# An eight-core two-layer decoder: the first layer's loads, weight folds and quantisation put in another order, with gamma and beta spread by a product

### What does this kernel compute?

```python
# x: (4, 256, 256) float32; ctx: (4, 256, 64); all weights are float32
x = x + linear_attention(layernorm(x), w_q, w_k, w_v, w_o, gate, M, z)     # first layer
def cross(p, ctx):                                                        # first layer
    kv  = ctx @ W_k.T + b_k
    sim = (p @ kv) @ kv.T * 256 ** -0.5
    sim = (sim - mean(sim)) * rsqrt(var(sim) + 1e-6) * gamma + beta
    return softmax(sim)
x = x + cross(layernorm(x), ctx)
def ternary(x, weight):                                                   # first layer
    w_scale = maximum(mean(abs(weight)), 1e-6)
    w_quant = clip(round(weight / w_scale), -1, 1)
    a_scale = clip(max(abs(x), axis=-1), 1e-8, None)
    x_quant = clip(round(x * 127 / a_scale), -127, 127)
    return (x_quant @ w_quant.T) * w_scale * a_scale / 127
x = x + ternary(layernorm(x), weight)
x = x + slot_attention(layernorm(x), Wq, Wk, Wv, Wg, Ws, Wo, g_norm)      # second layer
x = x + latent_attention(layernorm(x), ctx, Wq, w_kc_q, w_kc_kv, W_qr, W_kr, Wo)
x = x + experts(layernorm(x), ...)                                        # 16 routed, 2 shared
```

### Which lines change?

Everything up to the second layer's projections is put in another order.

- Loads: gamma and beta come as one row each, not spread over 128 partitions by the DMA; a product with ones spreads them in PSUM (`gb`), and ScalarE copies them out. The fold weights are no longer loaded group by group: query weights of two groups at a time (`fq0`, `fq2`), output weights by group, with the slot attention's `ws`, `wq`, `wk` ahead of the third group and the fourth behind `wg`. The ternary weights `wf` come behind the first fold loads.
- VectorE: the sum of absolute ternary weights no longer stands ahead of the first eviction (`evac_ht(0, OWN)`) but behind the second one; the ternary weights are rounded after `quantize(OWN)`; the own tile's attention output is finished before that of the other tile; the quantised layer norms 3 and 5 become `centre`, which subtracts the mean and takes the maximum, with the inverse root taken into the scale.
- TensorE: the folds are named one by one at other places; `ft2` and `fw2` move from between `cy1` and `ht41` to behind `k1`; `fw3` and `ft3` move from the slot attention to around `ht71`, in place of ten warm products; other warm products are added.
- Two late buffers take the room of earlier ones, since the last fold weights stay longer.

```diff
-    fold_order = ["fw0", "fa0", "fw1", "fb0", "fb1", "ft0", "fa2", "ft1", "fb2", "fb3", "fw2", "ft2", "fw3", "ft3"]
-    FOLDS_AFTER = {"ml1": 1, "ax0": 1, "ht11": 1, "ht20": 2, "bo0": 1, "bs0": 4, "cy1": 2, "hv1": 1, "ot1": 1}
...
+    order = ["ht00", "ht01", "aq", "ak", "av", "kv", "at", "ml1", "ml0", "gb", "ao1", "ax1", "fa0", "ao0", "ax0", "fb0", "fb1",
+             "ht11", "bo1", "bs1", "wsum", "ft0", "ht20", "fw0", "bo0", "bs0", "ft1", "fw1", "tq1", "cy1", "fa2", "fb2",
+             "fb3"]
+    D_ORDER = ["ht41", "so0", "so1", "q0", "tq0", "q1", "cy0", "k0", "k1", "ft2", "fw2", "ht60", "et0", "et1", "sp0", "sp1",
...
-               "g2", "bt2", "bt3", "v2", "g3", "o0", "o1", "v3", "hv1", "fw3", "o2", "o3", "ot0", "ot1",
-               "ft3", "dx", "ot2", "ot3"]
+               "g2", "bt2", "bt3", "v2", "g3", "o0", "o1", "v3", "hv1", "o2", "o3", "ot0", "ot1",
+               "dx", "ot2", "ot3"]
-    WARM_HT = [0, 0, 0, 0, 1, 0, 0, 10, 10]
+    WARM_HT = [0, 0, 0, 0, 0, 0, 0, 0, 10]
-    order += ["ht71", "qe0", "qe1"]
+    order += ["ft3", "ht71", "fw3", "qe0", "qe1"]
...
-        OT = carve(H, P)
-        JUNK = carve(2, 512)
+        OT = GS.rearrange("p a b -> p (a b)").rearrange("p (h t) -> p h t", h=H)
+        JUNK = KT.rearrange("p a b -> p (a b)").rearrange("p (a b) -> p a b", a=2)
# loads
+            load(SIM[0:1, 0, :], t["gamma"].partition_broadcast(1), "gb")
+            load(SIM[0:1, 1, :], t["beta"].partition_broadcast(1), "gb")
...
+            fold_queries(0, ())
+            fold_outputs(0, [("const", 16)])
             load(wf, t["ffn_w"], "c")
-            load(gamma, t["gamma"].partition_broadcast(P), "gb")
-            load(beta, t["beta"].partition_broadcast(P), "gb")
-            landed = [("aw", 16), ("gb", 32)]
...
-            group((WS, t["ws"], "ws"), (WQ, t["wq"], "wq"), after=landed[4:5])
+            fold_outputs(1, [("ao", 16)])
+            fold_queries(2, [("fq0", 32)])
+            group((WS, t["ws"], "ws"), after=[("fold0", 16)])
+            group((WQ, t["wq"], "wq"), after=[("fold1", 16)])
+            group((WK, t["wk"], "wk"), after=[("fq2", 32)])
+            fold_outputs(2, [("ws", 16)])
...
+            fold_outputs(3, [("wg1", 16)])
# TensorE
-            keep_warm("ht00", 13)
+            keep_warm("ht00", 17)
...
-            pe.wait_ge(s["wabs_ready"], 1)
-            pb = fill("wsum")
-            full(pe.matmul(pb[:, 0:1], ones, col[:, 0:1], start=True, stop=True), "wsum")
             evac("aq")
...
+            values_in(OWN)
+            values_in(0)
+            pe.wait_ge(loaded["gb"], 32)
+            pb = fill("gb")
+            full(pe.matmul(pb, ones[0:1, :], SIM[0:1].rearrange("p a b -> p (a b)"), start=True, stop=True), "gb")
+            attended_T(OWN)
+            keep_warm("ax1", 2)
+            attention_out(OWN)
+            fold("fa0")
+            attended_T(0)
+            keep_warm("ax0", 1)
+            attention_out(0)
+            fold("fb0")
+            keep_warm("ht11", 3)
             transpose_h(1)
...
+            fold("ft1")
+            fold("fw1")
+            keep_warm("tq1", 6)
...
             ternary_T(OWN)
+            keep_warm("cy1", 2)
             ternary(OWN)
-            after("cy1")
+            fold("fa2")
+            keep_warm("fb2", 4)
+            fold("fb2")
+            keep_warm("ht41", 6)
             transpose_h(4)
# VectorE
             layer_norm(0)
-            dve.wait_ge(loaded["c"], 16)
-            own.mark(dve.tensor_reduce(col[:, 0:1], wf, AX.XY, ALU.add, apply_absolute_value=True), s["wabs_ready"], 1)
             evac_ht(0, OWN)
...
             normalize(1)
+            evac_ht(1, OWN)
+            dve.wait_ge(loaded["c"], 16)
+            own.mark(dve.tensor_reduce(col[:, 0:1], wf, AX.XY, ALU.add, apply_absolute_value=True), s["wabs_ready"], 1)
             statistics((0,), rows)
...
+            def centre(n):
+                own.settle()
+                own.step(dve.tensor_scalar(HN[:, n, :], X[:, n, :], mv[:, n, 0:1], None, ALU.subtract))
+                own.settle()
+                own.step(dve.tensor_reduce(col[:, 12 + n:13 + n], HN[:, n, :], AX.X, ALU.max, apply_absolute_value=True))
...
             similarity_max(OWN)
+            weight_scales()
             attended(OWN)
             statistics((OWN,), rows)
+            centre(OWN)
             statistics((0,), sim)
-            normalize(3)
             quantize(OWN)
+            ternary_weights()
             inverse_root((0,), EPS_SIM)
```

More of the change, by code:

```diff
@@ L199, in decoder_kernel @@
         beta = carve(D)
+        gamma_at = at_col[0] - 2 * D
         amin = carve(2 * D)
@@ L213, in decoder_kernel @@
         FOLD3 = carve(H, 2 * D + DC)
-        late_folds_at = at_col[0] - HG * (2 * D + DC)
+        late_folds_at = at_col[0] + 2 * HG * (2 * D + DC)
         at_col[0] = 0
@@ L260, in decoder_kernel @@
         LOADS = ["x", "const", "aw", "ao", "kv", "c", "gb", "gnorm", "rope", "ws", "wk", "wq", "wo", "router", "fout"]
-        LOADS += [f"fold{g}" for g in range(GROUPS)] + [f"{w}{g}" for w in ("wv", "wg") for g in range(GROUPS)]
+        LOADS += ["fq0", "fq2"] + [f"fold{g}" for g in range(GROUPS)] + [f"{w}{g}" for w in ("wv", "wg") for g in range(GROUPS)]
         LOADS += [f"fin{g}" for g in range(4)]
@@ L275, in decoder_kernel @@
         quarter = lambda j: slice(j * 512, (j + 1) * 512)
-        LN_TILES = {0: (0, 1), 1: (OWN,), 2: (0,), 3: (OWN,), 4: (OWN,), 5: (0,), 6: (0,), 7: (OWN,), 8: (OWN,)}
+        LN_TILES = {0: (0, 1), 1: (OWN,), 2: (0,), 4: (OWN,), 6: (0,), 7: (OWN,), 8: (OWN,)}
         def h_count(k, n):
@@ L301, in _, with fold_queries, fold_outputs @@
             load(AO_W, t["attn_out"], "ao")
-            load(wf, t["ffn_w"], "c")
-            load(gamma, t["gamma"].partition_broadcast(P), "gb")
-            load(beta, t["beta"].partition_broadcast(P), "gb")
-            landed = [("aw", 16), ("gb", 32)]
[L306 to L311, removed]
-            group((WS, t["ws"], "ws"), (WQ, t["wq"], "wq"), after=landed[4:5])
-            group((WK, t["wk"], "wk"), (rin_T, t["rope_T"], "rope"), (rin_n, t["rope_n"], "rope"), after=landed[5:6])
+            load(SIM[0:1, 0, :], t["gamma"].partition_broadcast(1), "gb")
+            load(SIM[0:1, 1, :], t["beta"].partition_broadcast(1), "gb")
+            def fold_queries(g, after):
+                group((FOLD1[:, 2 * g:2 * g + 4], t["fold_rope"][:, 2 * g:2 * g + 4], f"fq{g}"),
+                      (FOLDQ[:, HG * g:HG * (g + 2)], t["fold_q"][:, HG * g:HG * (g + 2)], f"fq{g}"), after=after)
+            def fold_outputs(g, after):
+                heads = slice(HG * g, HG * (g + 1))
+                group((FOLD3[:, heads], t["fold_out"][:, heads], f"fold{g}"), after=after)
+            fold_queries(0, ())
+            fold_outputs(0, [("const", 16)])
+            load(wf, t["ffn_w"], "c")
+            fold_outputs(1, [("ao", 16)])
[4 more added lines that the diff above has]
+            fold_outputs(2, [("ws", 16)])
+            group((rin_T, t["rope_T"], "rope"), (rin_n, t["rope_n"], "rope"), after=[("wq", 16)])
             for n, (w, src) in enumerate(((WV, "wv"), (WG, "wg"))):
@@ L316, in _ @@
                     group((w[:, g], t[src][:, g], f"{src}{g}"), (w[:, g + 1], t[src][:, g + 1], f"{src}{g + 1}"),
-                          after=[[("wq", 16)], [("wk", 16)], [("wv1", 16)], [("wv3", 16)]][2 * n + g // 2])
+                          after=[[("wk", 16)], [("fold2", 16)], [("wv1", 16)], [("wv3", 16)]][2 * n + g // 2])
+            fold_outputs(3, [("wg1", 16)])
             sp.wait_ge(s["kr_ready"], 2)
@@ L371, in transpose_h @@
                     full(last, f"ht{k}{n}")
-                after(f"ht{k}{tiles[-1]}")
+                if k == 7:
+                    fold("fw3")
                 if k not in (2, 6):
@@ L375, in transpose_h, with fold @@
                         evac(f"ht{k}{n}")
[L377 to L387, removed]
+            def fold(name):
+                kind, g, last = name[:2], int(name[2:]), [None, None]
                 if kind == "fa":
                     pb = fill(name)
+                    pe.wait_ge(loaded[f"fq{g}"], 32)
                     for i in range(4):
-                        if i % 2 == 0:
-                            pe.wait_ge(loaded[f"fold{g + i // 2}"], 48)
                         for a in range(2):
@@ L414, in fold_step @@
                     return
-                pe.wait_ge(loaded[f"fold{g}"], 48)
+                pe.wait_ge(loaded[f"fold{g}"], 16)
                 pb = fill(name)
@@ L430, in fold_step, with values_in, attended_T, attention_out @@
                 full(last, name)
-            def after(name):
-                folds(FOLDS_AFTER.get(name, 0))
+            def values_in(n):
+                pb = fill(f"ml{n}")
+                pe.matmul(pb[:, 0:w], SQ[:, tile(n)], MZ, start=True, stop=True)
+                if n == OWN:
+                    evac("at")
```

(203 more changed lines are left out.)

13 lines of the change are left out of this document (removed).

### What does the profiler show before the change?

One profiled execution on the slowest core, in us unless ns is written; L12 is line 12 of the kernel. 1 busy time (PEld: TensorE's weight loads), 2 busy tenths in 40 slices (PEclk: granted clock), 3 DMA queues, 4 the chain that ended last, 5 costly groups with the idle time before them and its releaser, 6 DMA issues.

```text
span 188.7 us, 3130 instructions; the slowest of 8 cores (179.3 to 188.7 us)
## 1 busy us (share of the span) xinstructions
PE 170.9 (91%) x1217; PEld 134.5 (71%) x1217; DVE 98.7 (52%) x277; ACT 61.2 (32%) x157; POOL 5.1 (3%) x14
## 2 busy tenths in 40 slices
PE   7478989959989999999999999999868997999992
PEld 7367677749474995557765568988755786999990
DVE  2234574781528264286872223653189715855653
ACT  3103115521402423603183264611159801522120
POOL 1000000000026000000000000000000000000000
PEclk9958699975556999999999999999999999999999
DMA  6999999999988992004950001993000000000000
GB/s 154 175 182 318 263 259 302 276 410 296 277 296 201 297 318 91 0 3 151 290 229 0 0 3 42 331 330 136 0 0 0 3 0 0 3 0 0 3 0 30
DMA packets 6039, 26.76 MB, mean 142 GB/s; under 512 B 1078, under 2 KB 2185, under 8 KB 4361
## 3 DMA queue, kind: packets, MB, share of 16 engines
q1 hardware_dynamic: 6025, 26.56, 47.7%
HBM read 26.43 MB, written 0.13 MB: 141 GB/s over the span
## 4 chain that ended last, share of the span: by engine, by line
PE 66%; DMA 18%; DVE 9%; SPq 2%; issue 1%; ACT 1%; ACTq 0%; DVEq 0%
PE ps L351 28%; DMA arena<-in_fold_out 13%; PE ps L423 5%; DMA arena<-in_beta 5%; PE ps L681 4%; PE ps L784 3%; DVE arena L1349 3%; SPq L288 2%; DVE arena L1360 2%; PE ps L652 2%; PE ps L625 2%; PE ps L756 2%; PE ps L561 2%; PE ps L601 2%; PE ps L749 2%; PE ps L428 1%
## 5 line engine op out<-in xcount | busy, mean ns | idle before, releaser
L351 PE MATMUL ps<-dw,HT 128*128 128x512 f32 x48 | 24.8, 653 | 0.5 <-DVE HT L1109 0.5
L351 PEld LDWEIGHTS ps<-HT,dw 128*128 128x128 f32 x208 | 24.6, 192 | 0.8 <-issue 0.5
L351 PE MATMUL ps<-HT,dw 128*128 128x128 f32 x208 | 24.9, 276 | 0.0
L351 PEld LDWEIGHTS ps<-dw,HT 128*128 128x128 f32 x48 | 9.2, 208 | 10.0 <-issue 8.7
L360 PE MATMUL ps<-warm 128*128 128x128 f32 x86 | 13.6, 319 | 1.0 <-POOL warm L1036 1.0
L360 PEld LDWEIGHTS ps<-warm 128*128 128x128 f32 x86 | 12.7, 230 | 1.8 <-POOL warm L1036 1.0
L423 PEld LDWEIGHTS ps<-FB,arena 128*128 128x128 f32 x64 | 10.7, 261 | 1.5 <-issue 1.5
L423 PE MATMUL ps<-FB,arena 128*128 128x64 f32 x64 | 11.2, 349 | 0.2 <-ACT FB L836 0.2
L823 ACT ACTIVATE nt<-mv,const 128x1 f32<-128x1 f32 (+1 forms) x11 | 3.2, 295 | 24.4 <-DVE mv L1074 24.4
L1268 DVE TENSOR_TENSOR arena<-ps,const 128x512 f32<-128x512 f32 x8 | 5.2, 686 | 9.2 <-PE ps L638 5.4
L1029 ACT ACTIVATE arena<-ps,fb 128x128 f32<-128x128 f32 x18 | 5.5, 365 | 13.4 <-PE ps L351 13.3
(11 more groups left out here) (217 smaller groups left out, 283.3 us busy)
## 6 DMA issues: line engine op xcount, KB each, us to landing
arena<-in_fold_out SPq DMA_DIRECT2D x4, 1152.0 KB, 12.4
dw<-in_ffn_in SPq DMA_DIRECT2D x3, 1024.0 KB, 9.8
arena<-in_fold_q SPq DMA_DIRECT2D x4, 576.0 KB, 9.4
dw<-in_ffn_out SPq DMA_DIRECT2D x1, 2304.0 KB, 15.1
dw<-in_wv SPq DMA_DIRECT2D x4, 512.0 KB, 8.3
dw<-in_wg SPq DMA_DIRECT2D x4, 512.0 KB, 7.8
dw<-in_wo SPq DMA_DIRECT2D x1, 2048.0 KB, 10.2
dw<-in_ffn_in SPq DMA_DIRECT2D x1, 1536.0 KB, 8.5
```

The lines of the kernel that those rows point to most:

```text
L351: last = pe.matmul(dst, lhsT(c), rhs(c), start=(c == 0), stop=(c == C - 1))
```

### How fast was the old version?

| what | value |
|---|---|
| time, median of 3 runs | 190.69 us (190.32 to 192.79) |
| profiled execution: the slowest core's span | 188.7 us (core 4; the eight cores 179.3 to 188.7) |
| granted TensorE clock, mean of core 4 / core 2 | 0.919 / 0.979 |
| span of core 4 / core 2 | 188.7 / 179.3 us |
| PE, DVE, ACT busy | 170.9, 98.7, 61.2 us |
| bytes read / DMA packets | 26.43 MB / 6039 |

### Faster or slower?

The edit saved 4.1% of the run time.

The kernel after takes 183.26 us (median, 183.17 to 183.51) against 191.63 us (190.32 to 192.79): a ratio of 0.9591, 95% interval 0.9514 to 0.9667, faster by some 8.4 us. The profiled execution took 183.17 us; its slowest core spans 181.4 us. Executions in which the cores of one die run longer than those of the other at a lower granted clock, or which lie well above the kernel's fastest, are left out of the ratios; in some of them cores are granted about 0.81 of the clock up to the end, and one experiment is read on the cores without that.

A forecast was written before the change was run, and what follows sets the result against it. Until the projections start at 55.75 us, loads and their effect on TensorE's clock were taken as the bound; 10.2 us from an earlier start plus 2 us at full clock gave 190.7 - 12.2 = 178.5 us, range 172.5 to 184.5.

The forecast's parts named there:

- the start of the second layer's projections: Start of the slot projections on TensorE: put at about 45.5 us instead of 55.75, 10.2 us earlier.
- an earlier and faster start of the first products: TensorE's first products, freed from the ternary weights: start near 9.1 instead of 10.56 us, at full clock; about 3.4 us.
- the own tile being done first: Ahead of the projections: finishing the own tile first saves perhaps 1.5 us more.
- two folds that move away: Two folds (5.51 us) between the own tile's ternary product and the projections leave that place.
- The first projections: The projections' first stretch, at half clock before: at full clock it gives another 2 us.
- the two folds moved behind the projections: The folds from behind the ternary product, now behind the projections: cost some 2.8 us there at full clock.
- two others that leave the slot attention: Third and fourth folds leave the slot attention: save some 2.8 us again and fill a wait for a layer norm.
- 12.2 us forecast: Whole kernel: total gain claimed, from 190.7 to 178.5 us.
- The other side: VectorE's longer chain idles TensorE before the ternary transposes, half clock through the projections: about 193 us; chance of slower 0.05.
- the 1.8 that were estimated: Rounding of the ternary weights, newly in the own tile's chain on VectorE: an estimated 1.8 us.

### Why the time fell, and where the prediction was right and wrong

**The cause.** Before, one fold of query weights waited for the last group of fold loads, of which it needed only the query part; on the slowest core the group landed near 39.8 us. Seven of eight cores were idle there for 1.40 to 2.78 us, and then were granted half the clock, 1.2 instead of 2.4 GHz, until past 55 us. Reordering those loads alone, with no compute instruction moved, took the time from 190.33 to 191.00 us down to 181.98 and 182.69 us (ratio 0.9558, 0.9496 to 0.9621); the whole change measured 0.9591 (0.9514 to 0.9667). Filling the wait with twelve products whose result nobody reads, the loads as before, measured 0.9667 (0.9618 to 0.9715). So of the 4.4% that the reordered loads bring, 3.3%, or some 6 us, is the clock; the rest, some 2 us, is by difference the wait itself (the two intervals just meet). For the rest of the rebuilt layer the runs show no gain beside this: in the profiled executions the eight cores took 175.3 to 180.1 us with the loads reordered alone, and 177.7 to 181.4 us with the whole change.

The Trainium skill, "TensorE: Matmul & The Clock Gate", Part 1, says that a throttled clock is the default and that activity releases it. The traces agree as to the fall and the holding: the granted clock went from 1.00 to 0.50 behind the waits, and stayed at 1.00 where products filled them. In the kernel before it rose again only past 55 us.

**Right in the number, in part by luck: the start of the second layer's projections.** It was put at 45.5 us instead of 55.75, and came at 46.36 on the slowest core and at 44.27 on the fastest. But of the terms named for it (3.4 us for an earlier and faster start of the first products, 1.5 us for the own tile being done first, 5.5 us for two folds that move away; they make 10.4, where 10.2 was used) the runs bear out only the folds, and those at some 3 us. With the loads reordered alone it came at 49.45 us on the slowest core: 6.3 of the 9.4 us are the wait and the half clock behind it. The other 3.1 are about what the two folds, still ahead of the projections there, take at full clock (1.08 and 2.00 us). The first projections were to gain 2 us by the clock and gained 2.20 (5.90 to 3.70).

**Wrong: the two folds moved behind the projections would cost 2.8 us there and be paid back by two others that leave the slot attention.** They cost 2.98 us (1.90 and 1.08). They were not paid back: from the transposes behind the projections to the end it was 119.3 us on the core of before that kept its clock (core 2) and 119.1 us on the fastest core of after (core 0). A stretch of the slot attention on each, before and then after, with PE's busy time the first number behind the length:

```profile
100.00:120.00 20.00, 19.87 (x163) 16.76 (x162) 8.63 (x27) 7.96 (x16) 0.00 (x0) 1.00 0.50 199
```

```profile
100.00:120.00 20.00, 17.91 (x139) 14.81 (x138) 9.70 (x31) 5.96 (x14) 0.00 (x0) 1.00 0.56 198
```

TensorE is 2 us less busy and the stage is no shorter: the folds had filled its waits for the other engines. Where they stood on the one core (1.03 and 1.90 us), TensorE waits for ScalarE on the other:

```profile
105.34 2.02 PE L659 MATMUL ps<-arena 128*128 128x128 f32 x16 [0.99 <-ACT arena L966]
...
110.35 2.83 PE L688 MATMUL ps<-dw,arena 128*128 128x256 f32 x12 [0.87 <-ACT arena L992]
```

Of the 12.2 us forecast, 7.3 came in the spans of the two profiled executions (8.4 in the medians). These folds are the largest part of the difference, some 3 us. The projections started 0.9 us later than forecast, and behind the transposes the slowest core of after lost 1.2 us against the slowest of before; its clock was 0.91 from 120 to 140 us.

**Wrong: part of the reason for the earlier start.** The first products, freed from the wait for the ternary weights, were to start at 9.1 instead of 10.56 us. They started at 7.72 us, since the seventeen warm products ahead of them took 5.69 us and not the 7 that were counted on. But in the kernel before, with that one wait taken away alone, the time stayed (0.9985, 0.9922 to 1.0048): there the gain went into the waits for fold loads. For the own tile being done first no run shows a gain. The forecast named the load and the half clock behind it, yet gave the wait no price, and the clock one only at the folds and the first projections; the two are nearly all of the gain in time. It also took the load for that of group 2; it was the last group's.

**The other side, half avoided.** The feared course was that VectorE's longer chain leaves TensorE idle ahead of the ternary transposes and the clock at half. TensorE does wait there, 1.28 us behind six warm products. Without the six it waits 2.92 us, the clock falls to 0.50, and the kernel after takes 186.73 instead of 183.26 us: the price is some 3.5 us, where the forecast had put 193 against 178.5 us. The three passes that round the weights take 1.34 us there (0.48, 0.43, 0.43), under the 1.8 that were estimated.

### What carries over to other kernels?

Price a wait of TensorE by the granted clock of the work behind it, not by its own length: 1.4 to 2.8 us of waiting cost some 8 us here. Compare the cores of one execution before any experiment: one that by chance waited less (179.3 against 188.7 us) already shows what the others lose. Order the parts of a load, and split its semaphore, by what each product needs before rebuilding anything (here that alone brought as much as the whole change), and ask of each fold or other filler that is moved whether its old place was idle time.

### What was not expected of the hardware?

The clock falls on some cores and not on others at the same place. In the kernel after, cores 1, 2, 4 and 6 were granted 0.50 to 0.66 between 25 and 30 us and cores 0, 3, 5 and 7 were at 1.00 in that stretch; on cores 0 and 2 the waits ahead of it were the same, 0.52 and 0.36 us. Why is open. And the half clock outlasted the wait: before, core 4 was at 0.50 from 40 to 60 us though TensorE was busy in 4.49 us or more of every 5.

A third granted clock, 0.81, came mostly on pairs of cores: 0 with 1 and 4 with 5 in the profiled execution of the kernel before with two folds moved behind the key projections, at once with 1.00 on cores 2, 3, 6 and 7. It held from about 60 us to the end and cost some 20 us. The Trainium skill, "TensorE: Matmul & The Clock Gate", Part 1, tells of a peak-current limit that takes a whole die to 13/16 of the clock. The level agrees; in the profiled execution it took two cores of a die and left the other two at full speed, while other executions had mean clocks of 0.80 to 0.84 on all four cores of a die, and one on all eight. What brings it is open.
